# Turned rows of the routed experts read in the order of the banks; layernorm statistics of the second attention in four batches

## The diff under test

In the routed experts ScalarE and VectorE read the turned rows that TensorE made in step s-1 after the hidden tile of step s, where they read those of step s before; one of VectorE's splits of the weights moves from step 3 to step 1. In the second attention the statistics of the first 12 tiles are taken ahead of the steps, and those of the other 36 inside the steps, one tile per step, each batch of 12 with its own square root on ScalarE and its own refinement on VectorE. The small loads of the stage now stand behind the first of the four reloads, where they stood behind all four.

```diff
@@ routed_experts @@
-        LOW_AT = {1: [(0, 0)], 3: [(0, 1)], 4: [(0, 2)], 5: [(0, 3)], 6: [(1, 0), (1, 1)], 7: [(1, 2), (1, 3)]}
+        LOW_AT = {1: [(0, 0), (0, 1)], 4: [(0, 2)], 5: [(0, 3)], 6: [(1, 0), (1, 1)], 7: [(1, 2), (1, 3)]}
...
-                for _, b_x, k in turns_at(s):
+                for _, b_x, k in turns_at(s - 1) if s > 0 else ():
                     high(b_x, k)
...
-                for _, b_x, k in turns_at(s):
+                for _, b_x, k in turns_at(s - 1) if s > 0 else ():
                     low(b_x, k)
@@ Norm, used by relative_attention @@
+    def gather(self, dve, t):
+        return dve.bn_stats(self.stats[:, t, :], self.Hs[:, t, :])
+    def batch(self, dve, k, t0, t1):
+        dve.wait_ge(self.chain, 8 * k + 1)
+        for t in range(t0, t1):
+            last = dve.bn_aggr(self.meanvar[:, t, :], self.stats[:, t, :])
+        last.then_inc(self.chain, 1)
+        dve.wait_ge(self.chain, 8 * k + 2)
+        dve.tensor_scalar(self.vareps[:, t0:t1], self.meanvar[:, t0:t1, 1], LN_EPS, None, ALU.add).then_inc(self.chain, 1)
+    def finish(self, dve, k, t0, t1):
+        y0, newton, vareps, rstd = (tile[:, t0:t1] for tile in (self.y0, self.newton, self.vareps, self.rstd))
+        dve.wait_ge(self.root, k + 1)
+        dve.reciprocal(y0, self.std[:, t0:t1]).then_inc(self.chain, 1)
...
+    def roots(self, act, k, t0, t1):
+        act.wait_ge(self.chain, 8 * k + 3)
+        act.activation(self.std[:, t0:t1], self.vareps[:, t0:t1], ACT.Sqrt).then_inc(self.root, 1)
@@ relative_attention, sync @@
-            for t in range(0, NT, RELOAD):
-                sp.dma_start(Hs[:, t:t + RELOAD, :], rows[:, t:t + RELOAD, :]).then_inc(h_in[t // RELOAD], 16)
+            reload(0)
             for dst, src in loads:
                 sp.dma_start(dst, src).then_inc(w_in, 16)
+            for k in range(1, NT // RELOAD):
+                reload(k)
@@ relative_attention, scalar @@
+        def batch_at(h, lead):
+            k, left = divmod(h + lead, 16)
+            return k if left == 0 and 1 <= k < NT // RELOAD else None
...
-            norm.scalar(act)
+            norm.roots(act, 0, 0, RELOAD)
             act.wait_ge(w_in, W_ALL)
             for h in range(FIRST, LAST + 1):
+                k = batch_at(h, 7)
+                if k is not None:
+                    norm.roots(act, k, k * RELOAD, (k + 1) * RELOAD)
@@ relative_attention, vector @@
-            norm.vector(dve, h_in)
+            for t in range(RELOAD):
+                if t == 0:
+                    dve.wait_ge(h_in[0], 16)
+                last = norm.gather(dve, t)
+            last.then_inc(norm.chain, 1)
+            norm.batch(dve, 0, 0, RELOAD)
+            norm.finish(dve, 0, 0, RELOAD)
...
             for h in range(FIRST, LAST + 1):
+                k = batch_at(h, 6)
+                if k is not None:
+                    norm.finish(dve, k, k * RELOAD, (k + 1) * RELOAD)
...
                 read(outs_at(h))
+                k, i = divmod(h + 20, 16)
+                if 1 <= k < NT // RELOAD and i < RELOAD:
+                    if i == 0:
+                        dve.wait_ge(h_in[k], 16)
+                    last = norm.gather(dve, k * RELOAD + i)
+                    if i == RELOAD - 1:
+                        last.then_inc(norm.chain, 1)
+                k = batch_at(h, 8)
+                if k is not None:
+                    norm.batch(dve, k, k * RELOAD, (k + 1) * RELOAD)
```

More of the change, by code:

```diff
@@ L142, in __init__, with vector @@
         self.root = mem.sem("norm_root")
-    def vector(self, dve, loaded=None):
+    def gather(self, dve, t):
[11 more added lines that the diff above has]
+        dve.reciprocal(y0, self.std[:, t0:t1]).then_inc(self.chain, 1)
+        dve.wait_ge(self.chain, 8 * k + 4)
+        dve.tensor_tensor(newton, y0, y0, ALU.mult).then_inc(self.chain, 1)
+        dve.wait_ge(self.chain, 8 * k + 5)
+        dve.tensor_tensor(newton, newton, vareps, ALU.mult).then_inc(self.chain, 1)
+        dve.wait_ge(self.chain, 8 * k + 6)
+        dve.tensor_scalar(newton, newton, -0.5, 1.5, ALU.mult, ALU.add).then_inc(self.chain, 1)
+        dve.wait_ge(self.chain, 8 * k + 7)
+        dve.tensor_tensor(rstd, y0, newton, ALU.mult).then_inc(self.chain, 1)
+        dve.wait_ge(self.chain, 8 * k + 8)
+    def roots(self, act, k, t0, t1):
+        act.wait_ge(self.chain, 8 * k + 3)
+        act.activation(self.std[:, t0:t1], self.vareps[:, t0:t1], ACT.Sqrt).then_inc(self.root, 1)
+    def vector(self, dve):
         for t in range(NT):
-            if loaded is not None and t % RELOAD == 0:
-                dve.wait_ge(loaded[t // RELOAD], 16)
             last = dve.bn_stats(self.stats[:, t, :], self.Hs[:, t, :])
@@ L2756, in _, with reload @@
             rows = dram["h"][0:NT * P, :].rearrange("(t p) d -> p t d", p=P)
-            for t in range(0, NT, RELOAD):
-                sp.dma_start(Hs[:, t:t + RELOAD, :], rows[:, t:t + RELOAD, :]).then_inc(h_in[t // RELOAD], 16)
+            def reload(k):
+                tiles = slice(k * RELOAD, (k + 1) * RELOAD)
+                sp.dma_start(Hs[:, tiles, :], rows[:, tiles, :]).then_inc(h_in[k], 16)
+            reload(0)
             for dst, src in loads:
                 sp.dma_start(dst, src).then_inc(w_in, 16)
+            for k in range(1, NT // RELOAD):
+                reload(k)
             def write_probs(n):
```

## The program it belongs to

```python
h = _L0_tok_ref(x, ...)
h = h + _L0_attn_ref(_layernorm(h), ...)
h = h + _L0_ffn_ref(_layernorm(h), ...)      # shared experts, and 2 of 4 routed experts per token
h = h + _L1_attn_ref(_layernorm(h), ...)     # 16 heads, relative positions
h = h + _L1_ffn_ref(_layernorm(h), ...)
...
# routed experts
rh = relu(einsum('bsd,edf->bsef', x, rw1) + rb1)
eo = einsum('bsef,efo->bseo', rh, rw2) + rb2
gathered = take_along_axis(eo, topk_i[..., None], axis=2)
routed = (gathered * topk_w[..., None]).sum(axis=2)
...
def _layernorm(x, axis=-1, eps=1e-05):
    m = mean(x); v = var(x)
    return (x - m) / sqrt(v + eps)
```

## Baseline

| what | value |
|---|---|
| time, median of 3 runs | 4210.87 us (4202.05 to 4211.21) |
| the profiled execution's own time | 4249.72 us |
| its span | 4247.5 us, 76243 instructions |
| TensorE busy | 3703.2 us (87%) |
| VectorE busy | 2097.8 us (49%) |
| ScalarE busy | 1934.0 us (46%) |
| GpSimd busy | 1170.1 us (28%) |
| mean granted TensorE clock | 0.917 |

### One profiled run, no edit

How to read it: one execution, slowest core, us unless ns; L and a number is a source line. 1 busy time by engine, 2 the same in 40 slices (tenths; PEclk the granted TensorE clock), 3 DMA queues, 4 the chain that set the end, 5 groups by cost and what they waited for, 6 DMA issues and landing times. The chain is left out here.

```text
span 4247.5 us, 76243 instructions
## 1 busy us (share of the span) xinstructions
PE 3703.2 (87%) x28076; PEld 3161.8 (74%) x28076; DVE 2097.8 (49%) x5261; ACT 1934.0 (46%) x3854; POOL 1170.1 (28%) x1514
## 2 busy tenths in 40 slices
PE   6989888779999599899788888884999999995989
PEld 4666666569999498788677777773777777774878
DVE  3343444376666434433344444445666666665333
ACT  1233434344444343444455555552655555554454
POOL 0111211133333301154134334332334343432000
PEclk7576989789999799999899999996999999998999
DMA  6555766200000200200234344335999898892000
GB/s 144 122 127 122 156 134 144 67 13 0 0 0 0 96 1 20 70 1 15 94 98 119 100 109 120 95 84 139 224 206 210 202 206 203 206 204 58 0 30 30
DMA packets 338963, 421.55 MB, mean 99 GB/s; under 512 B 49840, under 2 KB 317616, under 8 KB 330176
## 3 DMA queue, kind: packets, MB, share of 16 engines
q1 hardware_dynamic: 314848, 389.04, 37.5%
q0 software_dynamic: 23808, 28.43, 3.5%
HBM read 242.26 MB, written 175.32 MB: 98 GB/s over the span
## 5 line engine op out<-in xcount | busy, mean ns | idle before, releaser
L2475 DVE TENSOR_REDUCE t_nmax<-t_natural 128x2 f32<-128x384 f32 x384 | 206.1, 551 | 434.1 <-PE t_natural L2241 433.9
L2389 ACT ACTIVATE t_pT<-t_flipped 128x384 f32<-128x384 f32 x384 | 181.1, 485 | 495.7 <-PE t_flipped L2259 495.4
L3033 ACT ACTIVATE a_bias_p<-a_bias_p,a_nmin 128x192 f32<-128x192 f32 x768 | 319.3, 470 | 106.2 <-DVE a_nmin L3150 105.6
L48 PE MATMUL rt_acc<-rt_w_hi,rt_hid_hi 128*128 128x256 f32 x864 | 256.0, 296 | 101.5 <-DVE rt_hid_lo L1949 101.5
L1796 POOL DMA_INDIRECT h<-rt_outb,rt_table x108 | 192.2, 1780 | 463.1 <-PE rt_banks L50 351.4
L1602 DVE TENSOR_TENSOR moe_hid_lo<-moe_hid,moe_hid_hi 128x512 fp32r<-128x512 f32 x192 | 136.2, 711 | 347.7 <-ACT moe_hid L1441 347.7
L1439 ACT ACTIVATE moe_hid_hi<-moe_banks,moe_b_now 128x512 fp32r<-128x512 f32 x192 | 132.4, 690 | 317.7 <-PE moe_banks L50 317.2
L48 PEld LDWEIGHTS rt_acc<-rt_w_hi,rt_hid_hi 128*128 128x128 f32 x864 | 169.4, 196 | 132.3 <-DVE rt_hid_lo L1949 124.8
L3150 DVE CUSTOM_DVE_ANT_0 a_bias_p<-a_natural,a_bias_p 128x192 f32<-128x192 f32 x768 | 228.2, 354 | 73.7 <-PE a_natural L2845 70.8
L49 PE MATMUL rt_acc<-rt_w_lo,rt_hid_hi 128*128 128x256 f32 x864 | 251.9, 292 | 0.0
L50 PE MATMUL rt_acc<-rt_w_hi,rt_hid_lo 128*128 128x256 f32 x864 | 250.3, 290 | 0.0
(11 more groups left out here) (358 smaller groups left out, 11419.4 us busy)
## 6 DMA issues: line engine op xcount, KB each, us to landing
rt_w_raw<-in_moe_w SPq DMA_DIRECT2D x54, 1024.0 KB, 5.2
skew_s<-a_rband SPq DMA_DIRECT2D x64, 768.0 KB, 4.6
a_punsk<-skew_p SPq DMA_DIRECT2D x128, 381.0 KB, 6.2
a_bias_p<-skew_s SPq DMA_DIRECT2D x256, 96.0 KB, 4.0
skew_p<-a_bias_p SPq DMA_DIRECT2D x256, 96.0 KB, 2.6
stack<-t_q SPq DMA_DIRECT2D x192, 112.0 KB, 2.3
stack<-t_k SPq DMA_DIRECT2D x192, 112.0 KB, 2.3
t_qs<-stack SPq DMA_DIRECT2D x64, 336.0 KB, 5.4
```

The source lines that it names most:

```text
L48: pe.matmul(out, lh, rh, start=start and k == 0, stop=False, skip_group_check=skip)
L2389: act.activation(out, flipped[:, u % 2, 0:GT].rearrange("p (i q) -> p i q", i=2), ACT.Exp).then_inc(exp_done, 1)
L2475: dve.tensor_reduce(out, natural[:, u % 2, 0:GT].rearrange("p (i k) -> p i k", i=2), AX.X, ALU.max, negate=True).then_inc(max_done, 1)
L3033: act.activation(tile, tile, ACT.Exp, bias=nmin[:, n % 2, t, 2 * i + e:2 * i + e + 1], scale=-1.0).then_inc(exp_done, 1)
```

## Measured

Change in run time: -3.5%.

The changed kernel took 4059.76 us, median of 4 runs (4033.43 to 4078.92), beside 4208.35 us for the kernel before in the same comparison (4202.05 to 4211.21). The ratio is 0.9645, with a 95% interval of 0.9588 to 0.9702: faster by 125 to 173 us. The time lies in the predicted range.

The account below looks back on a forecast made before the run. TensorE was meant to run without gaps in the routed experts, but idled 100.8 of 780 us behind ScalarE's read order. Terms -100 - 34 - 12 + 5 = -141 gave 4070 us, 8 times in 10 between 4040 and 4120.

Parts of the forecast that it names:

- TensorE's two idle times per block: Routed experts: ScalarE asks for turned rows before the ready hidden tile; taking that tile first removes both waits, about -100 us.
- Idle time, predicted -100 us: Routed experts: TensorE's 100.8 us of waits for the hidden tile's low half, two per block, go: about -100 us.
- The clock, predicted -34 us by 5% of the busy time: Routed experts: gaps pull the granted clock to 0.95; 5% of 679 us busy is another -34 us.
- The start of the second attention, predicted -12 us: Before its first TensorE work: 12 us of statistics and 2.5 us of aggregation leave; small loads limit this to -12 us.
- the small loads would end about 7 us earlier and become the later wait: Start of the second attention: small loads end about 7 us earlier but become the later wait, so only -12 us counted.
- The steps of the second attention, predicted +5 us: 36 other tiles, about 0.34 us each, move into the steps; with three square roots on ScalarE, +5 us charged.
- The strongest way to slower: Routed waits move to weights' loads; 36 steps lose 0.6 us each, batches 4 us: 4233 us; chance of slower 0.02.
- The sum: Whole kernel: -100 - 34 - 12 + 5 = -141 us, so about 4070 us.

## Afterwards

### Why the prediction was right, and which terms were off

**The main cause: the routed experts' reads were in another order than their banks.** The prediction said that TensorE's two idle times per block came from ScalarE asking for the next block's turned rows before the next hidden tile, which lay ready in its bank. This was right: ScalarE's longest wait for turned rows went from 5.6 to 0.6 us, and TensorE's 53 waits (100.8 us) became two (1.2 us). That stage fell from 784.6 to 632.6 us, which is -152.0 of the -164.6 us in the two changed places. With the routed edits alone, on the kernel before, the stage took 633.7 us, and the kernel's ratio to the one before was 0.9599 (0.9513 to 0.9685).

**ScalarE's order was 89.4 of the 152.0 us.** The prediction's story is ScalarE's: it stalls, and the hidden tile waits. It didn't say that VectorE has the same order, and that its wait counts banks and so was only released by ScalarE's read of the hidden tile (52 times in the trace of before, 223.7 us in all). With ScalarE's program alone turned the stage took 695.2 us, and 50.2 us of TensorE's idle time stayed. So 89.4 us came with ScalarE's order, and 62.6 us with VectorE's on top of it; VectorE's alone wasn't tried. Moving one of VectorE's weight splits is nothing: with it put back the stage took 632.7 us.

**Idle time, predicted -100 us: right.** It fell from 103.6 to 2.2 us.

**The clock, predicted -34 us by 5% of the busy time: right for the clock, but busy time held more.** Busy time fell by 51.6 us (683.36 to 631.79). With ScalarE's order alone turned, the gaps were of 1.2 us at most, the clock was at 1.00 and TensorE 646.80 us busy, so by difference 36.6 us are the clock. The other 15.0 us are the ends of gaps: 0.28 us for each of 54, in which the last product drains and the first one fills the pipeline. The prediction took the idle time alone as the price of a gap; each one cost 0.28 us more.

**The start of the second attention, predicted -12 us: measured -14.6 us.** The step that failed is that the small loads would end about 7 us earlier and become the later wait. Their issue ended 14.4 us behind VectorE's first statistics in the kernel before and 1.6 us behind them in the changed one, so 12.9 us earlier, and VectorE went from the last refinement into the tables that need these loads 0.03 us later, without a wait for them. All of the 12 us of statistics, 2.4 us of aggregation and the smaller operations on 12 columns in place of 48 came off the path.

**The steps of the second attention, predicted +5 us: measured +2.0 us.** Three kernels with the statistics inside the steps took 938.0, 937.2 and 938.0 us there, three without 936.0, 936.6 and 933.0 us. The means differ by 2.5 us, and the scatter of those without is 3.6 us, so the cost is small and its size stays open. VectorE got 16 us of work (570.87 to 586.76 us busy) and TensorE's busy time stayed at 897 us: the statistics went mostly into VectorE's idle time. Each of the three square roots cost ScalarE a table load to and one back (1283 ns each), and together 8.4 us of waiting for VectorE. TensorE was idle for 40.5 us in these steps, where it had been 38.1 us; no single wait holds the difference.

The Trainium skill, page "ScalarE: Activation LUTs", section "What ACT_TABLE_LOAD costs", gives about 1283 ns for the load and a drain of about 1380 ns with it; the load agrees to the nanosecond, and the drain doesn't show on the way back (the load starts 0.02 us behind the square root, and the exponential 0.02 us behind the load).

**The strongest way to slower** was that the waits would move to the weights' loads. They didn't: in the stage TensorE waited for no DMA, though data now moved at 128 GB/s where it had been 103.

**The sum** was -141 us, the parts in the trace make -164.6 us, and the timed medians -148.6 us, with an interval of 125 to 173 us. The range of 4040 to 4120 us held the 4059.76 us, although the busy time's term and the start's were too small, and the steps' too large. That 4070 us came within 11 us is in part luck: by the parts in the trace alone (4210.87 - 164.6 = 4046.3 us) it would have missed by 24 us, and the timed runs of one kernel scatter by 45 us (4033.43 to 4078.92).

### What to carry to other kernels

Where several engines share a ring of buffers, each reader's program should take them in the order in which the producer fills them: an engine that asks for a later buffer first makes a ready one wait, and a semaphore that counts buffers in their order then holds up the next reader as well. Look for a wait of an engine that is half idle, and see what stands behind it in that engine's program; then turn the order in all the readers, since one alone gave 89 of 152 us here. The price of a short gap in TensorE's work is more than its idle time: count the drain and fill (0.28 us each here), and a fall of the granted clock that may come with it (36.6 us of this stage).

### What the runs showed of the hardware that wasn't expected

Some gaps cost clock and others didn't. In the kernel before, the windows around the longer stall of two blocks in the routed experts were these (length, TensorE busy, granted clock, DMA share, GB/s):

```profile
2451.75:2454.13 2.38, 0.00 (x1) 1.00 0.02 7
2454.13:2455.18 1.05, 1.05 (x9) 1.00 0.00 0
2455.18:2458.50 3.32, 3.32 (x15) 0.52 0.00 0
2460.50:2473.00 12.50, 12.50 (x85) 1.00 0.43 107
...
2480.50:2482.89 2.39, 0.03 (x1) 0.94 0.00 0
2482.89:2487.85 4.96, 4.93 (x22) 0.69 0.00 0
```

After 2.38 us without work TensorE first went on at full clock for 1.05 us, and then had 3.32 us at 0.52, near the lower of its two levels (1.2 and 2.4 GHz), while it worked without a gap. In the second block the clock fell within the gap already (0.94 over its 2.39 us). The trace's record of the clock has 24 such falls in this stage. Seventeen came with one of the 26 gaps of 2.36 to 2.38 us, between 0.3 us ahead of the gap's end and 1.3 us behind it. Seven came up to 1.0 us behind a shorter gap of about 1.77 us, when the long one some 5 us ahead had left the clock at 1.00 (as from 2132.38 to 2137.86 us). So the length of a gap alone didn't decide. In the kernel with only ScalarE's order turned, the windows around the longer gap of a block show this:

```profile
2378.20:2379.43 1.23, 0.01 (x2) 1.00 0.05 20
2379.43:2385.00 5.57, 4.96 (x34) 1.00 0.00 1
```

There a gap of 1.23 us and another of 0.61 us behind it left the clock at 1.00, and the whole stage had 1.00. Where the fall comes late, a timeline shows slow products well behind the wait that they belong to. The Trainium skill, page "TensorE: Matmul & The Clock Gate", section "Part 1: The HAM clock gate (the "warmup" mystery)", says that the throttled state is the default and that activity releases it; the traces agree in the two levels and in the return to 1.00 under steady work.

The first attention, whose code is the same in all these kernels, had its last output product between 810.1 and 855.1 us in six profiled executions, with a granted clock of 0.82 in the shortest and 0.77 in the longest. These 45 us are as much as the spread of the changed kernel's timed runs (4033.43 to 4078.92), and the reason why stages were compared here and not only totals. What lets that clock differ from one execution to the next wasn't tried.
